# Fewer filler matmuls around three turns of x, and two vector subtractions placed elsewhere

**Profile.** The page is one execution under the profiler, slowest core; times in us unless marked ns, Lnnn a source line. Parts: engine busy times, 40 slices in busy tenths (PEclk is TensorE's granted clock), DMA queues, the critical chain, the costliest instruction groups (busy, mean ns, idle before and its releaser), DMA issues.

```text
span 474.1 us, 8637 instructions
## 1 busy us (share of the span) xinstructions
PE 432.0 (91%) x3450; PEld 331.2 (70%) x3450; DVE 337.1 (71%) x812; ACT 189.8 (40%) x375; POOL 74.6 (16%) x100
## 2 busy tenths in 40 slices
PE   7978899999999999970989977899999999999996
PEld 3878899999999888430534543566666655799995
DVE  2875898978967632789973247889894686887763
ACT  4543623513523101112601024878884233366771
POOL 4236059599100000000000000000000100000000
PEclk9988999999999999995899999999999999999998
DMA  7990200000000200999043795703204000019910
GB/s 258 354 286 11 85 6 1 1 1 0 1 0 2 90 0 1 332 376 355 2 159 134 251 364 205 255 18 130 90 2 153 27 3 1 2 40 320 317 35 24
DMA packets 37193, 55.60 MB, mean 117 GB/s; under 512 B 1024, under 2 KB 31248, under 8 KB 37152
## 3 DMA queue, kind: packets, MB, share of 16 engines
q1 hardware_dynamic: 37152, 55.03, 34.7%
HBM read 54.76 MB, written 0.26 MB: 116 GB/s over the span
## 4 chain that ended last, share of the span: by engine, by line
PE 63%; DVE 21%; issue 8%; ACT 3%; DMA 2%; POOL 1%; SPq 0%; POOLq 0%; DVEq 0%; ACTq 0%
PE bank L1735 12%; PE scores L1703 11%; PE scores L2265 6%; PE scores L2074 4%; PE bank L2108 3%; PE scores L1717 3%; PE bank L2283 2%; PE scores L2283 2%; PE bank L2090 2%; DMA sb_ctx<-in_ctx 2%; PE scores L2090 2%; PE scores L2004 2%; PE bank L1751 2%; PE bank L1737 1%; PE bank L1764 1%
## 5 line engine op out<-in xcount | busy, mean ns | idle before, releaser
L1585 PE MATMUL scores<-sb_identb 128*128 128x512 bf16 x170 | 41.3, 392 | 12.7 <-DVE sb_pt L1264 12.7
L1703 PE MATMUL scores<-sb_cols_hi,sb_qs 128*128 128x384 f32 (+1 forms) x192 | 45.3, 346 | 1.0 <-ACT sb_prob L696 1.0
L696 ACT ACTIVATE sb_prob<-scores,sb_nmax 128x1152 f32<-128x1152 f32 x16 | 19.4, 1216 | 59.3 <-DVE sb_nmax L1021 59.3
L532 POOL TENSOR_TENSOR sb_rstd<-sb_var,sb_half 128x2 f32<-128x2 f32 (+1 forms) x6 | 4.9, 809 | 231.7 <-DVE sb_var L917 176.6
L1585 PEld LDWEIGHTS scores<-sb_identb 128*128 128x128 bf16 x170 | 16.4, 101 | 33.2 <-issue 17.5
L1703 PEld LDWEIGHTS scores<-sb_cols_hi,sb_qs 128*128 128x128 f32 x192 | 34.5, 197 | 2.2 <-ACT sb_prob L696 1.3
L1019 DVE TENSOR_REDUCE sb_nmax<-scores 128x1 f32<-128x1152 f32 x16 | 21.7, 1354 | 15.3 <-PE scores L1703 15.3
L1735 PE MATMUL bank<-sb_pt,sb_ctx 128*128 128x256 f32 x128 | 29.0, 379 | 0.0
L1735 PEld LDWEIGHTS bank<-sb_pt,sb_ctx 128*128 128x128 f32 x128 | 23.7, 190 | 2.9
L1703 PE MATMUL scores<-sb_cols_lo,sb_qs 128*128 128x384 f32 (+1 forms) x96 | 24.6, 339 | 0.0
L855 ACT ACTIVATE sb_arena_q<-scores,sb_cols 128x128 f32<-128x128 f32 x64 | 21.6, 373 | 6.1 <-PE scores L2265 4.9
(11 more groups left out here) (524 smaller groups left out, 1135.7 us busy)
## 6 DMA issues: line engine op xcount, KB each, us to landing
sb_ctx<-in_ctx SPq DMA_DIRECT2D x6, 1024.0 KB, 6.8
sb_xnt<-in_ctxt SPq DMA_DIRECT2D x8, 512.0 KB, 3.4
sb_ring<-in_w1b SPq DMA_DIRECT2D x4, 1024.0 KB, 7.4
sb_ring<-in_w2b SPq DMA_DIRECT2D x4, 1024.0 KB, 10.2
sb_wA<-in_w1b SPq DMA_DIRECT2D x4, 1024.0 KB, 5.2
sb_wA<-in_w2b SPq DMA_DIRECT2D x4, 1024.0 KB, 8.9
sb_ring<-in_w2a SPq DMA_DIRECT2D x3, 1024.0 KB, 7.7
sb_ring<-in_w1a SPq DMA_DIRECT2D x2, 1024.0 KB, 7.5
```

What stands on the lines that cost most here:

```text
L696: act.activation(prob[:, k % 2, :].rearrange("p (j n) -> p j n", j=KEY_BANKS), scores[:, 0:KEY_BANKS, 0:CHUNK], ACT.Exp, bias=nmax[:, k:k ...
L1585: mm(bank, identb[:, :], identb[:, :].unsqueeze(1).broadcast_to([P, 4, P]), start=True, stop=True)
L1703: ins = mm(bk(j)[:, 0:part.stop - part.start], qs[k % 2][:, q, c, :], columns[:, c, part], start=n == 0, stop=n == 3 * KC - 1, skip_group_ ...
```

**Old kernel.**

| | before |
|---|---|
| median of 3 runs | 475.92 us (475.89 to 476.77) |
| the profiled execution's own time | 475.92 us |
| its span | 474.1 us |
| PE (matmul) busy | 432.0 us, 91% |
| DVE (VectorE) busy | 337.1 us, 71% |
| ACT (ScalarE) busy | 189.8 us, 40% |
| POOL (GpSimd) busy | 74.6 us, 16% |
| granted TensorE clock, mean | 0.975 |

**Computes.**

```python
x = x + L1_attn(layernorm(x))            # 16 heads, causal softmax, output matrix W_o
x = x + L1_ffn(layernorm(x))

def L1_ffn(x):                           # D = 256, F = 1024, 8 experts
    logits = einsum('bsd,ed->bse', x, gate_w)
    probs = softmax(logits)
    topk_probs, topk_idx = top_k(probs, 2)
    oh = one_hot(topk_idx, 8)
    h = einsum('bsd,fed,bske->bskf', x, w1, oh) + take(b1, topk_idx)
    h = gelu(h)
    y = einsum('bskf,def,bske->bskd', h, w2, oh) + take(b2, topk_idx)
    return sum(y * topk_probs[..., None], axis=-2)
```

**Patch.** The 21 filler matmuls ahead of the turn of the attention block's input become 15, and the 3 behind its transposes go. In the same way the 7 ahead of the attention's output matrix, the 11 ahead of the turn of the expert block's input, the 3 behind that turn's transposes and the 3 behind the turn of the gates are dropped; the 13 behind the gate matmuls become 20. On VectorE the subtraction `weights_lo(0, 1)` moves from the expert loop to just behind the gates, ahead of the wait for `count`, and in the loop `y_lo(e - 1)` now stands ahead of `weights_lo(e, 1)`. The data that is computed is the same.

```diff
@@ -1500,6 +1500,7 @@
             v.tensor_scalar(chosen_b, ahead, 2.0, None, ALU.is_lt).then_inc(sem["chosen"], 1)
             link(v.tensor_scalar(chosen, ahead, 2.0, None, ALU.is_lt))
             v.tensor_tensor(gates, chosen, expsum, ALU.mult).then_inc(sem["gate_done"], 1)
+            weights_lo(0, 1)
             v.wait_ge(sem["gate_done"], 1)
 
             v.wait_ge(sem["count_psum"], 1)
@@ -1552,13 +1553,12 @@
                     weights_lo(e, 0)
                 split_hidden(e, 4)
                 if e == 0:
-                    weights_lo(0, 1)
                     weights_lo(1, 0)
                     weights_lo(1, 1)
+                if e:
+                    y_lo(e - 1)
                 if e >= 2:
                     weights_lo(e, 1)
-                if e:
-                    y_lo(e - 1)
             y_lo(E - 1)
             v.wait_ge(sem["spread"], E)
             for t in range(T):
@@ -2131,8 +2131,8 @@
                 ins.then_inc(sem["yd_psum"], 1)
 
 
-            keep_clock(bk(5), 21)
-            turn_x(xl, 4, lambda: keep_clock(bk(5), 3))
+            keep_clock(bk(5), 15)
+            turn_x(xl, 4)
             for i, w in enumerate((wkp, mat("wq"))):
                 for o in range(G):
                     for c in range(KC):
@@ -2182,7 +2182,6 @@
             pe.wait_ge(sem["vbd_done"], 2)
             pair_sums(pte_evacuated, 1, bk(7), pte)
             pair_products(pte_evacuated, lambda a, r: vbe[:, a, r, :], bk(5), pte, "oe_psum")
-            keep_clock(bk(0), 7)
             pe.wait_ge(sem["oe_done"], 1)
             for t in range(T):
                 for g in range(G):
@@ -2192,15 +2191,14 @@
 
             keep_clock(bk(0), 8)
             mm(bk(5)[:, 0:P], ones[:, :], tail[:, :], start=True, stop=True).then_inc(sem["ranks_psum"], 1)
-            keep_clock(bk(0), 11)
-            turn_x(xl, 5, lambda: keep_clock(bk(0), 3))
+            turn_x(xl, 5)
             at = COLS["gate"][0]
             for t in range(T):
                 for c in range(KC):
                     ins = mm(bk(7)[:, t * E:(t + 1) * E], xt[:, c, t * P:(t + 1) * P], cols[:, at + c * E:at + (c + 1) * E],
                              start=c == 0, stop=c == KC - 1)
             ins.then_inc(sem["lg_psum"], 1)
-            keep_clock(bk(0), 13)
+            keep_clock(bk(0), 20)
 
             pe.wait_ge(sem["below"], 1)
             pe.wait_ge(sem["chosen"], 1)
@@ -2215,7 +2213,6 @@
             for t in range(T):
                 ins = mm(bk(4)[0:E, t * P:(t + 1) * P], gates[:, t, :], ident[:, :], start=True, stop=True)
             ins.then_inc(sem["gT_psum"], 1)
-            keep_clock(bk(0), 3)
 
             for i in range(E // 2):
                 pe.wait_ge(sem["pick_done"], i + 1)
```

**Effect.** New time over old: 1.0075, so slower.

The changed kernel took 478.66 us (median of 7 runs, 476.75 to 481.95) against 475.02 us for the kernel before (median of 7, 473.07 to 476.77): a ratio of 1.0075, 95% interval 1.0045 to 1.0105, so 3.6 us slower. Both kernels spread by some 1% from one execution to the next. The profiled execution of the changed kernel took 481.58 us, near the top of that spread, so its trace shows more loss than the median has.

A forecast was written before the change was run, and what follows sets the result against it. From the router on, one path was taken to bound the kernel: VectorE's small operations up to `pick`, then TensorE through the experts. Sum: 475.9 + 2.8 + 0.4 + 0.4 = 479.5 us, range 477.0 to 482.0.

The forecast's parts named there:

- The clock falls in the emptied gap, and the 20 fillers then take 6.1 us: Around the experts' turn of x: clock falls from 1.00 to 0.50; 20 fillers at 0.30 us each take 6.1 us.
- The count comes 2.8 us later: Behind the 20 fillers in TensorE's queue: fillers end at 407.5, the count was at 404.71, so +2.8 us on the path.
- what runs ahead of them: Gate matmuls ahead of the 20 fillers: slower at the low clock, an estimated 0.4 us more.
- The moved subtraction costs 1.0 us alone and hides behind the late count: VectorE behind the gates: `weights_lo(0, 1)` takes 1.22 us in a wait of 0.24, alone 1.0 us, hidden by the late count.
- The reordered split of the output holds the last expert by 0.4 us: At the end: `y_lo(6)` ahead of `weights_lo(7, 1)` starts that 1.22 us later, holding the last `output_f` some 0.4 us.
- The other removed fillers give back 0.1 us and cost 0.4 us: Other places where fillers went: at most 0.1 us given back, while gaps may cost clock, 0.4 us by estimate.

**Why the prediction was right.**

The time went the way that was forecast, mainly for the reason that was given: filler matmuls were taken out, the clock fell, and the count behind the 20 fillers came late. The forecast of 479.5 us from 475.92 is a ratio of 1.0075, and 1.0075 was measured; that the size agrees so closely is luck, as several terms were off. **The main cause is that two edits around the turn of x for the experts meet.** Without its 14 filler matmuls TensorE stands nearly empty there, its granted clock falls from 1.00 to 0.50 (2.4 to 1.2 GHz), and then 20 fillers, not 13, stand in its queue ahead of the small count that VectorE's router chain waits for. With only these edits made, and the 3 fillers behind the turn of the gates dropped, the kernel took 478.89 us against 474.83 (ratio 1.0086). With the 20 fillers but the gap filled it took 474.60 us against 474.39 (1.0009); with the gap empty but 13 fillers, 475.69 us (1.0020). Before, the count had 0.73 us to spare, waiting for VectorE; in the traces it came 0.61 us later with the 20 fillers alone, 0.76 us with the empty gap alone, and 3.59 us with both.

Point by point:

- *The clock falls in the emptied gap, and the 20 fillers then take 6.1 us.* Right in the changed kernel. The clock was 1.00 at 398 to 400 us, with TensorE idle, 0.59 in the next 2 us and 0.50 after; the 20 fillers took 6.05 us in the changed kernel and 6.65 us in the kernel with these edits alone. At full clock the same 20 took 4.48 us. It does not happen every time: in the profiled execution of the kernel with all the filler edits and VectorE's order as before (477.70 us), the clock held here and the count came only 0.61 us later from the turn; that execution lost 1.69 us behind the attention block's turn instead.
- *The count comes 2.8 us later.* It came 3.45 us later, counted from the turn. The fillers were priced well, but what runs ahead of them was put at 0.4 us and cost 1.28 us: the transposes went from 0.66 to 1.11 us and the gate matmuls from 1.06 to 1.88.
- *The moved subtraction costs 1.0 us alone and hides behind the late count.* It does hide: it ended at 408.53 us and VectorE then waited 1.71 us for the count; and the fillers alone, with VectorE's order as before, were as slow as the whole change (478.09 us against 474.83, 1.0075). Alone, together with the reordered split of the output, VectorE's new order cost 2.9 us (477.74 us against 474.83, 1.0065), where the forecast's terms give 1.0 + 0.4. In its trace the direct delay was 0.80 us, close to the price; what the sum had no term for is the clock, which fell behind the longer wait (TensorE waited 0.98 us and not 0.18), so that the gather of the experts' rows took 5.58 us and not 4.10.
- *The reordered split of the output holds the last expert by 0.4 us.* Right in kind; it measured 0.56 us in the changed kernel and 0.55 us with VectorE's order changed alone.
- *The other removed fillers give back 0.1 us and cost 0.4 us.* Undersized. With only the fillers around the turn for the attention block changed the kernel lost 1.0 us (475.78 us against 474.83, 1.0024), and in the changed kernel, where the clock did fall there, 8 matmuls took 3.68 us and not 1.99 and all behind them came 1.69 us later. Ahead of the output matrix a fall in one execution made 1.99 us into 3.53, but delayed the turn behind it by only 0.16 us. That gap was not run alone.

These misses do not show in the sum, partly because not every execution loses the clock in every gap. The profiled execution of the changed kernel lost 5.70 us (1.69 behind the attention block's turn, 3.45 up to the count, 0.56 at the tail), where the medians differ by 3.6. The Trainium skill, "TensorE: Matmul & The Clock Gate", section "What's actually happening", says that what the gate looks at runs freely and does not restart with the kernel, so that the moment of a change differs from run to run. The runs agree that it differs: the changed kernel took 476.75 us at a mean granted clock of 0.973 in one run and 481.95 us at 0.964 in another. Behind the same 1.81 us of idle TensorE ahead of the output matrix the clock held in the changed kernel's trace and fell in that of the kernel with the filler edits alone. How often each gap loses it per execution was not measured, so the 3.6 us cannot be split exactly.

**What to carry to other kernels.**

A filler matmul is priced by two things: what it keeps at full clock behind it, and what useful small matmul stands behind it in the queue. Fillers put after an empty gap are the worst of both, since when the clock has fallen they run at half rate in front of what they were to help; put them into the gap, and end them before the data comes. Measure the parts together too: here VectorE's new order (0.65% alone) and the filler edits (0.75% alone) made 0.75%, as the moved subtraction hides behind a count that comes late anyway.

**What was not expected of the hardware.**

With VectorE's order changed alone, the clock fell although no wait of TensorE nearby was longer than 0.98 us. TensorE waited 0.75 us ahead of the count and 0.98 us ahead of the gather and was busy for 1.25 and 1.20 us of the two stretches of 2 us before the clock fell; it then read 0.61 and 0.53. And like gaps had unlike ends: around the attention block's turn (waits of 1.28 and 0.78 us) the clock fell in the changed kernel and held in the kernel with only these fillers changed, and ahead of the output matrix (1.81 us) it held in one trace and fell in another. So a single trace tells what such a gap can cost and not what it costs on average.
